# Cross-attention and a routed feed-forward layer: the output projection of every chunk in plain f32, delta scaled on ScalarE, and a new order around the last chunk

## The chip, the cores and the metric

The kernel runs on one core of one Trainium2 chip. The metric is the device time of one execution in microseconds (us). Engines by name: TensorE (PE; its weight loads are PEld), VectorE (DVE), ScalarE (ACT), GpSimd (POOL) and SyncE (SP), which here only issues transfers.

## What is computed

```
h = layernorm(x)                                # 2048 tokens x 256
q, k, v = h @ Wq.T + bq, ctx @ Wk.T + bk, ctx @ Wv.T + bv     # 16 heads of 16
p = exp(clip(q.k / 4)) with masked keys at exp(-50), normalised over 64 keys
delta = layernorm(rs * ((p @ v) @ Wo.T + bo)) * gamma + beta
x = x + delta
h2 = layernorm(x)
top 2 of 8 experts by softmax(h2 @ gate_w.T), weights normalised to sum 1
x + sum_e weight_e * gelu(h2 @ wd_e.T + bd_e) @ wu_e.T + gelu(h2 @ ws_d.T + bs_d) @ ws_u.T + biases
```

Inputs, weights and output are f32. There are 32 batches of 64 tokens, each with 64 context tokens.

## The kernel before

The program is written engine by engine: each engine has its own block, in which every instruction and every wait on a semaphore stands in the order in which the engine takes it. Nothing is scheduled by a planner, so an instruction that waits holds back all that stands behind it on its engine.

**Attention.** The tokens are cut into 8 chunks of 256 (`NCH`, chunk number `c`), and each engine's `attend(c)` is its share of one pass. In pass `c` TensorE makes the scores of the chunk in two halves (`scores`, 8 matmuls each), the keys and queries of the next chunk, weighs the values (`weigh`), projects the attention result of the chunk before (`project_out(c - 1)`), makes the next chunk's values, weighs the rest, sums the denominators and transposes the tokens of chunk `c + 2`. ScalarE takes the exponentials and copies queries (`take_q`), keys (`take_k`) and values (`take_v`) out of PSUM; VectorE caps the exponentials (`cap`), divides (`divide`), and takes the projected result (`take_delta`) with its statistics (`delta_stats`); GpSimd makes the small coefficients (`coef_delta`, `coef_y`, `coef_x`), adds beta to x (`add_beta`) and makes remainders.

Most products are made from rounded parts: an operand `w` is split into `w_hi` (rounded, type fp32r) and `w_lo` (the remainder), and three matmuls hi·hi, hi·lo and lo·hi stand for one in f32. Each rounded matmul is one instruction in the profile; a plain f32 matmul is two. For the projection ScalarE rounds the attention result `ctxn` into `ctxn_hi` (`round_attention`, L610), and GpSimd subtracts to get `ctxn_lo` (`rest_of_attention`, L1124). The last chunk is projected in plain f32 already (`project_last_out`).

**Delta.** `add_delta(c)` on VectorE subtracts the mean and multiplies by gamma (L858), then multiplies by the row's coefficient and adds x (L864), each in two instructions of 128x256; `y_stats` follows. Which chunk's delta is added in which pass is the table `DELTA_IN`.

**Mixture.** The tokens then go through in 4 groups of 512 (`NG`, group number `g`), and each engine's `mix(g)` is its share: four down-projections (`down`), routing (`choose` and `combine` on VectorE), the combine weights transposed (`combine_to_rows`) and broadcast (`broadcast_combine`), `weigh_experts` on VectorE, rounding on ScalarE (`gc_hi`, L726), remainders (`gc_lo`: three of four tiles on VectorE, L1006, the third on GpSimd, L1215), and the up-projections (`shared_up` L516, `experts_up` L525: 48 matmuls a group, the last 16 with `gc_lo`). Lines L266 and L525 are the helpers through which nearly all matmuls go, so the tiles' names tell them apart.

In the names of the profile, `h2t_hi` and `h2t_lo` are the parts of the transposed normalised tokens before the mixture, `p_sb` the capped exponentials, `parts` the routing weights, `g_sb` the activated down-projections.

## Time and profile before

| | |
|---|---|
| median of 3 runs | 182.9 us (182.25 to 183.2) |
| the profiled execution | 182.81 us, of which the span is 181.0 us |
| TensorE busy | 162.5 us (90%), mean granted clock 0.989 |
| VectorE, ScalarE, GpSimd busy | 139.7, 118.3 and 81.9 us |

The span goes from the first to the last instruction; 1.8 us of the profiled execution lie outside it. A share of busy time is a mean over stages: the attention passes, the transition from the last pass to the first group, and the groups have different limits, so the stages are to be read one by one.

### The profile page before, as it was taken

To read this page: it belongs to the slowest core of one execution; us is meant where nothing else is said; L and a number is where in the kernel's file an instruction comes from. 1 tells how busy PE (TensorE), PEld (TensorE's weight loads), DVE (VectorE), ACT (ScalarE), POOL (GpSimd) and SP (SyncE) were. 2 spreads that over 40 slices of the span, in tenths; PEclk is the share of its full clock that TensorE was granted. 3 is DMA by queue.
4 is the path that set the end of the run, shared out by engine and by line. 5 is a ranking of instruction groups with operands and counts; after the bars stand their busy time and mean duration, and the time that the engine had idled before them with its cause. 6 is when DMAs were issued, how large, how long until landed. Compare 5 with 4: busy or idle time off the path is not lost.

```text
span 181.0 us, 4444 instructions
## 1 busy us (share of the span) xinstructions
PE 162.5 (90%) x1712; PEld 136.3 (75%) x1712; DVE 139.7 (77%) x394; ACT 118.3 (65%) x260; POOL 81.9 (45%) x128
## 2 busy tenths in 40 slices
PE   0799989999998999989997797869999999999991
PEld 0587759989797898978986475549986987796890
DVE  0828868799899798977976778999899972884752
ACT  3068679998887889787986484439086728705700
POOL 2361571285796867868975034273222400230110
PEclk9999999999999999999999999996999999999999
DMA  5959530020100200000000000000030002003003
GB/s 190 360 174 313 217 126 5 0 62 0 62 2 4 58 4 4 0 0 5 5 0 4 0 0 0 0 4 2 0 116 4 0 29 87 4 0 116 0 2 118
DMA packets 7135, 9.39 MB, mean 52 GB/s; under 512 B 625, under 2 KB 5194, under 8 KB 7114
## 3 DMA queue, kind: packets, MB, share of 16 engines
q1 hardware_dynamic: 6826, 8.58, 14.0%
q10 hardware_dynamic: 288, 0.52, 0.9%
q8 instruction: 13, 0.21, 0.5%
q14 instruction: 8, 0.07, 0.1%
HBM read 7.01 MB, written 2.10 MB: 50 GB/s over the span
## 4 chain that ended last, share of the span: by engine, by line
PE 60%; DVE 16%; POOL 11%; ACT 5%; issue 3%; DMA 3%; SPq 0%; POOLq 0%
PE bank L266 27%; PE bank L525 14%; PE bank_s L266 13%; PE bank L516 3%; DVE p_sb L814 3%; DMA ctx_sb<-in_ctx_t 3%; ACT qbd L615 2%; DVE y_sb L864 2%; PE bank L276 2%; POOL x_sb L1133 2%; POOL ctx_lo L1118 1%; POOL ctxn_lo L1124 1%; DVE u_sb L858 1%; DVE ctxn L829 1%; ACT e_sb L653 1%
## 5 line engine op out<-in xcount | busy, mean ns | idle before, releaser
L721 ACT ACTIVATE g_sb<-bank_s,const_sb 128x512 f32<-128x512 f32 x16 | 11.0, 686 | 18.6 <-PE bank_s L266 18.5
L814 DVE TENSOR_SCALAR p_sb<-e_sb,e_cap 128x512 f32<-128x512 f32 x32 | 17.6, 580 | 4.8 <-ACT e_sb L653 4.6
L653 ACT ACTIVATE e_sb<-bank_s 128x512 f32<-128x512 f32 x32 | 17.6, 604 | 4.9 <-PE bank_s L266 4.9
L627 ACT ACTIVATE kt_sb<-bank,bk_par,const_sb 128x256 f32<-128x256 f32 x30 | 14.8, 604 | 6.6 <-PE bank L266 6.6
L525 PE MATMUL bank<-wup_hi,gc_hi 128*128 128x256 f32 x64 | 17.4, 305 | 1.4 <-ACT gc_hi L726 1.4
L266 PE MATMUL bank_s<-qbd,kt_sb 64*128 64x128 f32 x256 | 18.6, 285 | 0.0
L266 PEld LDWEIGHTS bank_s<-qbd,kt_sb 64*128 64x128 f32 x256 | 15.5, 187 | 2.5 <-issue 1.8
L615 ACT ACTIVATE qbd<-bank,bq_place,const_sb 128x256 f32<-128x256 f32 x30 | 14.5, 564 | 3.8 <-PE bank L266 3.7
L525 PE MATMUL bank<-wup_lo,gc_hi 128*128 128x256 f32 x64 | 16.9, 301 | 0.0
L1215 POOL TENSOR_TENSOR gc_lo<-g_sb,gc_hi 128x512 fp32r<-128x512 f32 x4 | 5.9, 1480 | 23.4 <-ACT gc_hi L726 23.4
L645 ACT ACTIVATE vbd<-bank 64x128 f32<-64x128 f32 x64 | 13.9, 267 | 2.6 <-PE bank L266 2.3
L525 PEld LDWEIGHTS bank<-wup_hi,gc_hi 128*128 128x128 f32 x64 | 13.2, 207 | 1.6 <-ACT gc_hi L726 1.5
L1118 POOL TENSOR_TENSOR ctx_lo<-ctx_sb,ctx_hi 128x512 fp32r<-128x512 f32 x6 | 7.7, 1286 | 12.8 <-DVE ctx_hi L801 12.8
L266 PE MATMUL bank_s<-h2t_hi,wdn_hi 128*128 128x512 f32 x32 | 13.2, 412 | 0.0
L525 PEld LDWEIGHTS bank<-wup_lo,gc_hi 128*128 128x128 f32 x64 | 13.2, 206 | 0.0
L726 ACT ACTIVATE gc_hi<-g_sb 128x512 fp32r<-128x512 f32 x16 | 9.8, 630 | 4.6 <-DVE g_sb L1000 4.6
L1124 POOL TENSOR_TENSOR ctxn_lo<-ctxn,ctxn_hi 128x512 fp32r<-128x512 f32 x7 | 9.4, 1345 | 7.4 <-ACT ctxn_hi L610 7.0
L266 PE MATMUL bank_s<-h2t_hi,wdn_lo 128*128 128x512 f32 x32 | 12.6, 395 | 0.0
L266 PE MATMUL bank_s<-h2t_lo,wdn_hi 128*128 128x512 f32 x32 | 12.6, 394 | 0.0
L266 PE MATMUL bank<-p_sb,vbd 128*32 128x64 f32 x512 | 10.8, 222 | 1.8 <-DVE p_sb L814 1.8
L1006 DVE TENSOR_TENSOR gc_lo<-g_sb,gc_hi 128x512 fp32r<-128x512 f32 x12 | 11.9, 1048 | 0.0
L266 PEld LDWEIGHTS bank<-p_sb,vbd 128*32 128x32 f32 x512 | 8.0, 109 | 4.9 <-issue 2.5
(166 smaller groups left out, 485.6 us busy)
## 6 DMA issues: line engine op xcount, KB each, us to landing
ctx_sb<-in_ctx_t SPq DMA_DIRECT2D x8, 256.0 KB, 2.7
out_y<-y_sb SPq DMA_DIRECT2D x8, 256.0 KB, 2.3
x_sb<-in_x SPq DMA_DIRECT2D x1, 1024.0 KB, 6.5
x_sb<-in_x SPq DMA_DIRECT2D x2, 256.0 KB, 4.5
x_sb<-in_x SPq DMA_DIRECT2D x1, 512.0 KB, 6.8
wdn_sb<-in_wdn SPq DMA_DIRECT2D x1, 512.0 KB
wup_sb<-in_wup SPq DMA_DIRECT2D x1, 512.0 KB
bgb_sb<-in_rows_bgb SPq DMA_DIRECT2D x1, 384.0 KB, 5.9
```

Of the source, the lines that this page charges most:

```text
L266: return nc.tensor.matmul(o, w, m, start=first, stop=last)
L525: return nc.tensor.matmul(o, w, m, start=False, stop=last, skip_group_check=True)
L615: done = nc.scalar.activation(qbd[:, slot, hf, j, :], src, ACT.Identity, bias=bq_place[:, hf, j:j + 1], scale=place[:, j:j + 1])
L627: done = nc.scalar.activation(kt_sb[:, hf, :, par, :], src.rearrange("p (b s) -> p b s", s=S), ACT.Identity, bias=bk_par[:, hf, par:par + ...
L645: done = nc.scalar.activation(vbd[S * par:S * par + S, c % 2, 2 * g + n, :, par, :], src.rearrange("p (q d) -> p q d", d=HD), ACT.Copy)
L653: nc.scalar.activation(e_sb[:, b % 2, :].rearrange("p (h r q) -> p r h q", h=KT, r=2), src[:, b % 2], ACT.Exp, scale=SCORE_SCALE).then_inc ...
L721: nc.scalar.activation(g_sb[:, m, :], b_d[m % 2][:, :], ACT.Gelu, bias=vec_sb[:, C_BD + m:C_BD + m + 1]).then_inc(g_ready, 1)
L726: nc.scalar.activation(gc_hi[:, m, :], g_sb[:, m, :], ACT.Copy).then_inc(gc_hi_ready, 1)
L814: V.tensor_scalar(p_sb[:, b, :, :, :].rearrange("p h j s -> p (h j s)"), e_sb[:, b % 2, :], e_cap[:, bass.ds(c * BPC + b, 1)], E_LO, ALU.m ...
L1006: V.tensor_tensor(gc_lo[:, m, :], g_sb[:, m, :], gc_hi[:, m, :].bitcast(f32), ALU.subtract).then_inc(gc_lo_ready, 1)
L1118: G.tensor_tensor(ctx_lo[:, c % 2, :, :], ctx_sb[:, c % 2, :, :], ctx_hi[:, c % 2, :, :].bitcast(f32), ALU.subtract).then_inc(ctx_lo_ready, 1)
L1124: G.tensor_tensor(ctxn_lo[:, :, :], ctxn[:, :, :], ctxn_hi[:, :, :].bitcast(f32), ALU.subtract).then_inc(ctxn_lo_ready, 1)
```

## The change

- `project_out` is plain f32 for every chunk: four matmuls with `ctxn` and `wo_sb`, in place of twelve. `round_attention`, `rest_of_attention` and the split of Wo go.
- `scale_delta` on ScalarE computes `y * coef + (-mean * coef)` in place; VectorE's `add_delta` is left with two operations of 128x512 (times gamma, plus x). GpSimd makes the product `nmc_d` of negated mean and coefficient, one small instruction more per chunk.
- `take_v` copies in four instructions per chunk, not eight, each twice as large.
- The second half of the scores stands before the weighing; the third and fourth exponential wait for `p_sb`, so that `e_sb` is free.
- The third tile's `gc_lo` goes from GpSimd to VectorE.
- GpSimd's pass has another order: `add_beta` first, `rest_of_ctx` just before `coef_delta`.
- Around the last pass and the first group the order is new on all engines: the delta of chunk 4 is added in pass 7, that of chunk 5 in the first group, those of 6 and 7 in the second.
- Six plain f32 matmuls of a zeroed tile stand at TensorE's start (`WARM`).

```
-DELTA_IN = {3: 0, 4: 1, 5: 2, 6: 3}
+DELTA_IN = {3: 0, 4: 1, 5: 2, 6: 3, 7: 4}
...
             def project_out(c):
-                pe.wait_ge(ctxn_hi_ready, c + 1)
+                pe.wait_ge(ctxn_ready, c + 1)
...
-                for t in range(TPC):
-                    o, tok = b_o[:, t * H:(t + 1) * H], slice(t * P, (t + 1) * P)
-                    for k in range(KT):
-                        matmul(o, ctxn_hi[:, k, tok], wo_hi[:, k, :], k == 0, False)
-                        matmul(o, ctxn_hi[:, k, tok], wo_lo[:, k, :], False, False)
-                    if t == 0:
-                        pe.wait_ge(ctxn_lo_ready, c + 1)
-                    for k in range(KT):
-                        done = matmul(o, ctxn_lo[:, k, tok], wo_hi[:, k, :], False, k == KT - 1)
...
                 else:
                     transpose_h2(0)
+                    transpose_h2(1)
+                scores(c, 2)
                 pe.wait_ge(vbd_ready, c + 1)
                 weigh(c, 0)
                 weigh(c, 1)
-                scores(2, c % 2)
-                if not nxt:
-                    transpose_h2(1)
                 if c:
                     project_out(c - 1)
...
-                combine_to_rows(g)
+                if g:
+                    combine_to_rows(g)
                 down(g, 2)
+                if g == 0:
+                    combine_to_rows(g)
...
+            pe.wait_ge(warm_set, 1)
+            for n in range(WARM):
+                matmul(b_pv[:, 0:CH], dent[:, 0:P], dent[:, :])
...
+            def scale_delta(c):
+                act.wait_ge(coef_o, c + 1)
+                for t in range(TPC):
+                    n = c * TPC + t
+                    done = nc.scalar.activation(tile(y_sb, c, t), tile(y_sb, c, t), ACT.Identity,
+                                                bias=nmc_d[:, n:n + 1], scale=coef_d[:, n:n + 1])
+                done.then_inc(u_ready, 1)
...
             def add_delta(c):
...
                 dve.wait_ge(u_ready, c + 1)
-                for t in range(TPC):
-                    n = bass.ds(c * TPC + t, 1)
-                    done = V.scalar_tensor_tensor(tile(y_sb, c, t), u_sb[:, t, :], coef_d[:, n],
-                                                  tile(x_sb, c, t), ALU.mult, ALU.add)
-                done.then_inc(y_ready, 1)
+                rows = chunk(y_sb, c).rearrange("p (t d) -> p t d", d=H)
+                V.tensor_tensor(rows, rows, gamma_sb.unsqueeze(1).broadcast_to([P, TPC, H]),
+                                ALU.mult).then_inc(weighed_delta, 1)
+                dve.wait_ge(weighed_delta, c + 1)
+                V.tensor_tensor(chunk(y_sb, c), chunk(y_sb, c), chunk(x_sb, c), ALU.add).then_inc(y_ready, 1)
...
-                for m in (0, 1, 3):
+                for m in range(PM):
                     rest_of_weighed(g, m)
```

What moves on the engines is seen best in the program's order. TensorE, second pass (`attend(1)`), from the weighing to the end of the projection's first half (128 tokens; the same five rows follow for the other half), before:

```order
L266 MATMUL bank<-p_sb,vbd 32x64 x16
L266 MATMUL bank_s<-qbd,kt_sb 128x128 x8
L266 MATMUL bank<-wo_hi,ctxn_hi 128x256
L266 MATMUL bank<-wo_lo,ctxn_hi 128x256
L266 MATMUL bank<-wo_hi,ctxn_hi 128x256
L266 MATMUL bank<-wo_lo,ctxn_hi 128x256
L266 MATMUL bank<-wo_hi,ctxn_lo 128x256 x2
```

and now, where the scores stand ahead of the weighing and the projection (`wo_sb,ctxn`) is four plain matmuls, with the first two of the values' matmuls behind it:

```order
L263 MATMUL bank_s<-qbd,kt_sb 128x128 x8
L263 MATMUL bank<-p_sb,vbd 32x64 x16
L263 MATMUL bank<-wo_sb,ctxn 128x256 x4
L263 MATMUL bank<-wv_hi,ctx_hi 128x256
L263 MATMUL bank<-wv_lo,ctx_hi 128x256
```

The second scores have changed places with the first weighing, and ten rows of projection, for both halves of the tokens, have become one.

VectorE, last pass (`attend(7)`), from the end of chunk 6's division to the start of chunk 7's, before:

```order
L833 TENSOR_TENSOR ctxn<-bank,ctxn 128x512
L814 TENSOR_SCALAR p_sb<-e_sb,e_cap 128x512 x2
L938 TENSOR_TENSOR h2t_lo<-bank,h2t_hi 128x2x256
L814 TENSOR_SCALAR p_sb<-e_sb,e_cap 128x512 x2
L938 TENSOR_TENSOR h2t_lo<-bank,h2t_hi 128x2x256
L837 TENSOR_TENSOR y_sb<-bank,wobv_sb 128x512
L845 BN_STATS sto<-y_sb 128x6 x2
L850 BN_AGGR mvo<-sto 128x2 x2
L820 STREAM_TRANSPOSE dent<-bank 128x256
```

and now:

```order
L834 TENSOR_TENSOR ctxn<-bank,ctxn 128x512
L815 TENSOR_SCALAR p_sb<-e_sb,e_cap 128x512 x2
L936 TENSOR_TENSOR h2t_lo<-bank,h2t_hi 128x2x256 x2
L815 TENSOR_SCALAR p_sb<-e_sb,e_cap 128x512 x2
L858 TENSOR_TENSOR y_sb<-y_sb,bgb_sb 128x512
L861 TENSOR_TENSOR y_sb<-y_sb,x_sb 128x512
L838 TENSOR_TENSOR y_sb<-bank,wobv_sb 128x512
L866 BN_STATS st<-y_sb 128x6 x2
L872 BN_AGGR mv<-st 128x2 x2
L846 BN_STATS sto<-y_sb 128x6 x2
L851 BN_AGGR mvo<-sto 128x2 x2
L821 STREAM_TRANSPOSE dent<-bank 128x256
```

Both splits (`h2t_lo`) stand together ahead of the second pair of caps, and the delta of chunk 4 (L858, L861) with its statistics (L866, L872) has come in front of the division.

VectorE, first group (`mix(0)`), from the end of the routing to the first weighted tile, before:

```order
L858 SCALAR_TENSOR_TENSOR u_sb<-y_sb,mean_o,bgb_sb 128x256 x2
L864 SCALAR_TENSOR_TENSOR y_sb<-u_sb,coef_d,x_sb 128x256 x2
L871 BN_STATS st<-y_sb 128x6 x2
L877 BN_AGGR mv<-st 128x2 x2
L938 TENSOR_TENSOR h2t_lo<-bank,h2t_hi 128x2x256 x2
L837 TENSOR_TENSOR y_sb<-bank,wobv_sb 128x512
L845 BN_STATS sto<-y_sb 128x6 x2
L850 BN_AGGR mvo<-sto 128x2 x2
L858 SCALAR_TENSOR_TENSOR u_sb<-y_sb,mean_o,bgb_sb 128x256 x2
L864 SCALAR_TENSOR_TENSOR y_sb<-u_sb,coef_d,x_sb 128x256 x2
L871 BN_STATS st<-y_sb 128x6 x2
L877 BN_AGGR mv<-st 128x2 x2
```

and now:

```order
L838 TENSOR_TENSOR y_sb<-bank,wobv_sb 128x512
L936 TENSOR_TENSOR h2t_lo<-bank,h2t_hi 128x2x256 x2
L858 TENSOR_TENSOR y_sb<-y_sb,bgb_sb 128x512
L861 TENSOR_TENSOR y_sb<-y_sb,x_sb 128x512
L866 BN_STATS st<-y_sb 128x6 x2
L872 BN_AGGR mv<-st 128x2 x2
L846 BN_STATS sto<-y_sb 128x6 x2
L851 BN_AGGR mvo<-sto 128x2 x2
L998 TENSOR_TENSOR g_sb<-g_sb,bank 128x512 x2
```

Two deltas with their statistics have become one, which stands behind the splits; `take_delta` of the last chunk (`wobv_sb`) has gone to the front.

## Rows read from the trace of the kernel before

**Rows 1.** The page: span, busy times, and the chain that ended last.

```profile
span 181.0 us, 4444 instructions
...
PE 162.5 (90%) x1712; PEld 136.3 (75%) x1712; DVE 139.7 (77%) x394; ACT 118.3 (65%) x260; POOL 81.9 (45%) x128
...
PE 60%; DVE 16%; POOL 11%; ACT 5%; issue 3%; DMA 3%; SPq 0%; POOLq 0%
```

**Rows 2.** Windows: length; PE, PEld, DVE, ACT, POOL busy; granted clock; DMA share; GB/s.

```profile
26.79:37.74 10.95, 10.95 (x165) 9.59 (x165) 9.10 (x25) 10.75 (x31) 3.15 (x5) 1.00 0.02 4
26.79:93.89 67.10, 65.65 (x982) 57.27 (x981) 57.99 (x141) 59.34 (x152) 46.41 (x68) 1.00 0.05 14
93.89:121.97 28.08, 22.05 (x212) 16.37 (x208) 22.77 (x71) 15.21 (x29) 11.54 (x22) 1.00 0.01 1
121.97:129.49 7.52, 7.52 (x49) 7.52 (x50) 6.91 (x30) 4.39 (x8) 2.87 (x4) 0.77 0.00 1
140.20:146.14 5.94, 5.94 (x49) 5.94 (x50) 5.43 (x25) 3.59 (x7) 2.56 (x2) 1.00 0.00 0
146.00:162.66 16.66, 16.66 (x108) 13.95 (x107) 11.27 (x38) 8.51 (x14) 2.55 (x2) 1.00 0.10 32
```

**Rows 3.** TensorE's waits: us in total, times, longest.

```profile
PE bank L266 <- DVE h2t_lo L938: 2.1, 2, 1.4
PE bank L266 <- DVE p_sb L814: 1.8, 2, 1.2
PE bank L266 <- POOL ctxn_lo L1124: 1.4, 2, 0.9
PE bank L525 <- ACT gc_hi L726: 1.4, 1, 1.4
PE bank L484 <- DVE parts L989: 1.3, 1, 1.3
```

**Rows 4.** TensorE's timeline, start: start us, duration us, instructions.

```profile
5.88 3.75 PE L266 MATMUL bank<-ctx_sb,wk_sb 128*128 128x256 f32 x8 [5.88 <-DMA ctx_sb<-in_ctx_t]
...
13.73 1.89 PE L266 MATMUL bank<-ctx_sb,wk_sb 128*128 128x256 f32 x8
```

**Rows 5.** VectorE's timeline, start.

```profile
0.85 0.27 DVE L1039 MEMSET dent<- 128x256 f32 x1 [0.85 <-PEq L1306]
...
6.49 1.45 DVE L1054 TENSOR_SCALAR h_sb<-x_sb,mv,rstd 128x256 f32<-128x256 f32 x2
```

**Rows 6.** TensorE's timeline: the second chunk's projection and the last chunk's.

```profile
32.66 0.39 PE L266 MATMUL bank<-wo_hi,ctxn_hi 128*128 128x256 f32 x1
32.88 0.28 PE L266 MATMUL bank<-wo_lo,ctxn_hi 128*128 128x256 f32 x1
...
34.18 0.28 PE L266 MATMUL bank<-wv_hi,ctx_hi 128*128 128x256 f32 x1
...
108.31 1.89 PE L266 MATMUL bank<-wo_sb,ctxn 128*128 128x256 f32 x8
110.04 1.04 PE L458 MATMUL bank<-const_sb,h_sb 128*128 128x128 f32 x8
```

**Rows 7.** Groups of instructions: busy us, mean ns, idle before.

```profile
L645 ACT ACTIVATE vbd<-bank 64x128 f32<-64x128 f32 x64 | 13.9, 267 | 2.6 <-PE bank L266 2.3
L1006 DVE TENSOR_TENSOR gc_lo<-g_sb,gc_hi 128x512 fp32r<-128x512 f32 x12 | 11.9, 1048 | 0.0
L726 ACT ACTIVATE gc_hi<-g_sb 128x512 fp32r<-128x512 f32 x16 | 9.8, 630 | 4.6 <-DVE g_sb L1000 4.6
L595 ACT ACTIVATE h_sb<-x_sb,nmr,rstd 128x256 f32<-128x256 f32 x14 | 7.6, 600 | 0.0
```

**Rows 8.** Timelines of VectorE and TensorE: the fourth pass, and a delta alone.

```profile
62.53 0.68 DVE L794 TENSOR_TENSOR ht_lo<-bank,ht_hi 128x512 fp32r<-128x512 f32 x1
63.38 0.33 PE L266 MATMUL bank<-ht_hi,wq_hi 128*128 128x256 f32 x1
64.83 1.90 DVE L864 SCALAR_TENSOR_TENSOR y_sb<-u_sb,coef_d,x_sb 128x256 f32<-128x256 f32 x2
113.14 0.88 DVE L864 SCALAR_TENSOR_TENSOR y_sb<-u_sb,coef_d,x_sb 128x256 f32<-128x256 f32 x2
```

More of the change, by code:

```diff
@@ L345, in values, with scores @@
                     done.then_inc(v_psum, 1)
-            def scores(b0, slot):
+            def scores(c, b0):
+                if b0:
+                    pe.wait_ge(e_ready, BPC * c + b0)
                 for b in (b0, b0 + 1):
@@ L407, in attend @@
                     pe.wait_ge(k0_ready, 2)
-                scores(0, c % 2)
+                scores(c, 0)
                 if c == 0:
@@ L544, in mix @@
                 if g == 0:
[L545 removed]
+                    project_out(NCH - 1)
                 if nxt:
@@ L661, in attend @@
                 exp(c, 1)
-                if c:
-                    round_attention(c - 1)
+                if not nxt:
+                    take_h2t(0)
+                    take_h2t(1)
                 if 0 < c < NCH - 2:
@@ L921, in attend @@
                 if last:
-                    split_h2t(1)
+                    add_delta(DELTA_IN[c])
                 if c:
                     take_delta(c - 1)
+                if last:
+                    y_stats(DELTA_IN[c])
+                if c:
                     delta_stats(c - 1)
@@ L1009, in mix @@
             def mix(g):
-                nxt, after = g < NG - 1, g < NG - 2
+                nxt = g < NG - 1
                 if g == 0:
                     combine(0)
+                    take_delta(NCH - 1)
                 else:
@@ L1015, in mix @@
                     write(2 * g - 1)
-                if after:
-                    add_delta(2 * g + 4)
-                    y_stats(2 * g + 4)
+                if g == 1:
+                    add_delta(6)
+                    y_stats(6)
                 if nxt:
```

125 lines of the change are left out of this document (51 added, 74 removed).

## The prediction

> **What bounds the kernel now.** I read the page first. TensorE is busy 162.5 us of a span of 181.0, and the chain that ended last runs on it for 60% of the time, with 16% on VectorE and 11% on GpSimd [rows 1]. A share of 90% is an average, so I read the stages next [rows 2]. In the attention loop a clean pass takes 10.95 us, in which TensorE is busy 10.95: there every TensorE instruction added or removed is paid in full. The six passes from 26.79 to 93.89 take 67.10 us with TensorE busy 65.65, so 1.45 us are waits. From the scores of the last chunk (93.89) to the first expert-up matmul (121.97) lie 28.08 us, in which TensorE is busy only 22.05 and VectorE 22.77: neither is full, they wait for each other in turns. From there on the mixture is TensorE's again (16.66 us of 16.66 in one group). The chain of the two stages is thus not the same, and the change touches both. The list of TensorE's waits says where its idle time lies: 5.88 us for the first transfer [rows 4], and [rows 3] 2.1 for the low halves of the transposed tokens, 1.4 for the remainder that GpSimd makes of the attention result, 1.4 for the first rounded weighted tile, 1.3 for the routing parts. The last two lie in the 28 us of the transition, and most of the low halves and of the 1.8 us for capped probabilities too.
>
> **The first microseconds.** The first eight instructions of the keys take 3.75 us, the same eight on the next chunk 1.89 [rows 4]: a factor of two, which is that of the two levels of TensorE's clock (1.2 and 2.4 GHz), after an engine that had stood idle for 5.88 us. (The column of the granted clock shows 1.00 there, so the durations have to tell it.) The change puts six plain f32 matmuls, twelve instructions, ahead of them. They need only the tile that VectorE zeroes, at 0.85 + 0.27 = 1.12 us [rows 5]. At the slow price of 3.75/8 = 0.47 us at most, twelve end by 1.12 + 5.6 = 6.7, so they delay the keys by 0.8 us at most; if the clock rises after some 3.7 us of work as before, eight are slow and four fast, and they end at 5.8, under the wait for the transfer (5.88). The keys then cost 1.89 in place of 3.75. Gain: 1.86 at best, 1.86 − 0.8 = 1.1 at worst. What could be late next is the first token tile, normalised by 6.49 + 1.45 = 7.94 [rows 5]; the keys end at about 7.8 and half the values stand ahead of the transposes, so it isn't. I take **−1.5**.
>
> **The projection.** Before, a chunk's three products run from 32.66 to 34.18 = 1.52 us: twelve matmuls at 0.12, and 0.10 more for the first after a plain f32 one (0.22 from first to second) [rows 6]. The trace also holds the new form: the last chunk's projection is already plain, eight instructions from 108.31 to 110.04 = 1.73 us [rows 6]. The values behind it now take the 0.10 of the switch. So each of seven chunks costs 1.73 + 0.10 − 1.52 = +0.31 us, and TensorE has no cover for it in the six full passes: 6 × 0.31 = +1.9; the seventh lies in the transition and is counted there. Were the plain form's row short by the 0.2 by which its modelled duration (1.89) exceeds its spacing, the six would cost +3.1. A rule stands against this edit. The Trainium skill (FP8 and Floating Point Precision, TensorE Precision Notes) gives a true FP32 matmul four passes through the array, and TensorE: Matmul & The Clock Gate (Back-to-back issue gap) gives N/2.4 + 2.5 ns for a pass when warm, 109 ns for 256 columns. By these an estimate for plain f32 is 16 passes = 1.74 us against 12 = 1.31, +0.43 per chunk; the row has the same price for the plain form and 0.12 for a rounded pass, so its difference is smaller. By the pages the six passes would lose 2.6 in place of 1.9, and the forecast would be 0.7 higher.
>
> What the plain form removes is a chain: rounding on ScalarE (seven at about 0.63 us, the price of the same shape in [rows 7]), the subtraction on GpSimd, and TensorE's wait for it. The stalls are 1.4 us in two places [rows 3]. Taken with the windows: −1.45, I take **−1.5**. GpSimd's order also changes: it adds beta and makes coefficients while VectorE is still early in the pass, and comes to the context's remainder afterwards. It is busy 46.4 of 67.1 us before and loses seven subtractions, so that stays covered; if it did not, the keys of the next chunk would wait. The six passes: **+1.9 − 1.5 = +0.4**.
>
> **Scores ahead of the weighing, V in four pieces, delta scaled on ScalarE.** The second scores now need the first two exponentials instead of sitting behind the weighing. The 24 matmuls of keys and queries lie between, 24 × 0.12 = 2.9 us, so in a full pass the wait is nothing. In the first pass the wait for capped probabilities (part of the 1.8 us in [rows 3]) may shrink, as one rounding and one GpSimd subtraction are gone: **−0.2** (0 to −0.5). ScalarE loses four of eight small copies of 0.27 us per chunk, the others double in length, and it gains two scalings of 0.60 (the price of the same form, [rows 7]): 4 × 0.27 less at most, 1.2 more, and 0.63 less for the rounding, about level. It is busy 59.3 of 67.1 us; hidden by TensorE, worth up to 0.3 us a pass if that cover were gone. VectorE's four operations with a scalar operand (a pair at 0.88 when nothing collides, at 1.90 when something does, [rows 8]) become two of 128x512, nearest row 0.68 [rows 8]. VectorE gains slack of some 0.5 us a pass; TensorE hides that.
>
> **The transition.** Here is most of the change. (a) The fifth chunk's delta and its statistics move from behind the routing to VectorE's time before the last division, where it waits for TensorE; (b) both halves of the transposed tokens are made and split before the third exponential; (c) the sixth chunk's delta goes behind the last chunk's `take_delta` and the splits; (d) the combine's transposes come after the third down-projection. Count from 93.89. VectorE's work before the first weighted tile is its 22.77 us, less the second weighted tile, which already lies inside the stretch (0.7 at the price of 128x512 in [rows 8]), less two deltas that shrink from about 1.75 to 1.3 (two pairs at 0.88, then two operations near 0.65; 0.9 in all): 21.2. To this come 0.6 for the first rounding on ScalarE [rows 7], and I allow 0.3 for the wait in the routing, where GpSimd makes an exponential: 22.1. TensorE's work is 22.05 + 0.31 = 22.4. Both engines would fit in 22.4; as they still hand over to each other some four times I add 0.5: 22.9 in place of 28.08, **−5.2**. Bounds: 22.4 (−5.7), and no gain (+0.3) if the waits only move. What is late next is VectorE, with the deltas and two sets of statistics ahead of the weighing.
>
> **The clock in the first experts.** The first group's 48 expert-up matmuls take 7.52 us at a mean granted clock of 0.77, the next group's 5.94 at 1.00 [rows 2]. The drop follows a stretch in which TensorE stood idle for 6.0 of 28.08 us. With about 0.5 us of idle left I expect no drop: 7.52 − 5.94 = **−1.6** (bound: 0).
>
> **The third remainder** moves from GpSimd to VectorE, one tile of 128x512 per group. VectorE's three took 1.05 each on average, against 0.68 for a subtraction of that shape elsewhere [rows 7, 8]. If GpSimd's own remainder beside them was what stretched them, four now take 2.7 where three took 3.1; if not, 4.2. They are needed behind 32 matmuls of 0.12, 3.9 us after the start: hidden, 0. If they were late the price would be up to one remainder, 0.7 per group; the range of the transition holds that.
>
> **Sum** against the profiled execution's 182.81 us, which is 0.09 below the median of the runs: 182.81 − 1.5 − 0.2 + 0.4 − 5.2 − 1.6 = **174.7 us**.
>
> **The rivals.**
> *The clock falls all the same* in the first experts, since the chip's own reading of what is idle is not mine. For it: it fell once, at just this place. Against it: in the six passes, with 1.45 us of waits in 67.1, it stayed at 1.00 [rows 2]. 174.7 + 1.6 = 176.3.
> *VectorE's queue keeps half of the wait.* It carries the last division, the routing and two statistics one behind the other, and any wait in it stops the rest. The transition gives 2.6 in place of 5.2: 177.3.
> *The reorder does nothing* and TensorE waits as long as before, elsewhere: 28.08 + 0.31, with the clock as before: 174.7 + 5.5 + 1.6 = 181.8.
> *Slower than before: VectorE and GpSimd collide in the full passes.* The queries start 0.17 us after VectorE's remainder of the tokens ends (62.53 + 0.68 = 63.21 against 63.38) [rows 8]. An operation that collides with one of GpSimd's costs VectorE 1.0 more (the pair at 1.90 against 0.88). GpSimd now begins each pass with the addition of beta, just where the remainder is made. One collision per pass costs 1.0 − 0.17 = 0.8, six cost 5.0: 179.7, still faster. Slower begins where the six lose 183.8 − 174.7 = 9.1, that is with 1.5 + 0.17 = 1.7 us of collisions per pass; with two collisions ahead of the remainder, 6 × 1.85 = 11.1: 185.8. Against it: before, with GpSimd busy 46.4 of 67.1 us, TensorE never waited for that remainder [rows 2, 3]. The Trainium skill has the mechanism (SBUF — State Buffer, Who interferes with whom): VectorE with two SBUF inputs contends with a GpSimd instruction that reads SBUF, and the remainder has one input in PSUM.
>
> **How the numbers follow.** The forecast 0.52; the clock 0.16; half the wait kept 0.17; nothing gained 0.05; collisions 0.05, of which 0.03 slower; the rest for what I have not seen. A measurement here tells about 0.5% (0.9 us) from no change; all cases but the last two are faster by far more: faster 0.93, same 0.03, slower 0.04. The forecast's own bounds are 182.81 − 1.86 − 0.5 − 0.2 − 5.7 − 1.6 = 172.95 below and, with the worse start and price of the projection, 174.7 + 0.4 + 1.2 = 176.3 above. The range reaches to the case of half the wait: 172.9 to 177.8.
>
> **What would show it.** The first keys at about 1.9 us and the first scores near 14.1; passes of 11.26 us without a wait for GpSimd; eight instructions in 1.73 us for each projection; 22.9 us from the last scores to the first expert-up matmul; 48 matmuls in 5.94 at a clock of 1.00; groups of 16.7 as before. Passes of 12 us with TensorE waiting for VectorE or ScalarE would make it wrong, and so would over 2 us of idle in the transition.

## The result and the profile after

The changed kernel takes **172.69 us** (median of 4 runs, 171.92 to 172.99) against 182.57 us of the kernel before on the same chip: ratio 0.9449, 95% interval 0.9404 to 0.9494. That is 9.9 us less, where 8.1 were forecast, and 0.2 us below the low end of the range. The profiled executions are 182.81 and 172.51 us.

The page of the changed kernel, where [rows 1] stand for before:

```profile
span 170.7 us, 4371 instructions
...
PE 164.6 (96%) x1696; PEld 137.3 (80%) x1696; DVE 132.6 (78%) x381; ACT 121.1 (71%) x237; POOL 66.5 (39%) x124
...
PE 80%; DVE 13%; ACT 2%; issue 2%; POOL 1%; POOLq 0%
```

TensorE is busy 2.1 us longer, and the span is 10.3 us shorter. The windows, against [rows 2] (length; busy times; clock): the first pass, the six passes behind it, the transition, the first group's 48 expert matmuls, and the two groups behind.

```profile
13.93:24.84 10.91, 10.34 (x141) 7.70 (x140) 8.13 (x21) 7.75 (x16) 6.04 (x7) 1.00 0.61 210
24.84:91.77 66.93, 66.93 (x958) 57.63 (x957) 55.67 (x134) 59.47 (x128) 37.78 (x67) 1.00 0.06 16
91.77:114.43 22.66, 21.84 (x208) 16.40 (x205) 21.43 (x67) 16.23 (x29) 9.11 (x21) 1.00 0.01 2
114.43:120.19 5.76, 5.76 (x49) 5.76 (x49) 5.33 (x24) 5.74 (x11) 3.10 (x5) 1.00 0.00 0
120.19:153.18 32.99, 32.99 (x214) 27.70 (x213) 26.54 (x93) 19.60 (x34) 4.72 (x10) 1.00 0.10 33
```

TensorE's waits, against [rows 3]:

```profile
PE bank L263 <- DVE dent L1039: 1.2, 1, 1.2
PE bank L263 <- DVE p_sb L815: 0.5, 2, 0.3
...
PE bank_s L263 <- ACT e_sb L639: 0.3, 1, 0.3
...
PE bank L508 <- ACT gc_hi L721: 0.2, 1, 0.2
```

The waits for `h2t_lo`, `ctxn_lo` and `parts` are gone. By the stages of the two spans (181.0 and 170.7):

| stage | before | after | measured | forecast |
|---|---|---|---|---|
| up to the first scores | 15.55 | 13.93 | −1.62 | −1.5 |
| first pass | 11.24 | 10.91 | −0.33 | −0.2 |
| six passes | 67.10 | 66.93 | −0.17 | +0.4 |
| transition | 28.08 | 22.66 | −5.42 | −5.2 |
| first group's 48 expert matmuls | 7.36 | 5.76 | −1.60 | −1.6 |
| rest of the mixture to the last write | 48.47 | 47.97 | −0.50 | 0 |
| last write to the end | 3.2 | 2.5 | −0.7 | 0 |

The 7.36 us are the 48 matmuls alone; the window of 7.52 in [rows 2] reaches 0.16 us beyond them.

### The profile page after: what moved, and what is told of

The parts are those of the page before. It is cut to its first block, busy times and chain, and to the rows that moved or that the text cites. A ratio compares the mean times of both kernels' runs of the same rounds, so it can differ in the third digit from the quotient of the medians.

```text
span 170.7 us, 4371 instructions
## 1 busy us (share of the span) xinstructions
PE 164.6 (96%) x1696; PEld 137.3 (80%) x1696; DVE 132.6 (78%) x381; ACT 121.1 (71%) x237; POOL 66.5 (39%) x124
## 4 chain that ended last, share of the span: by engine, by line
PE 80%; DVE 13%; ACT 2%; issue 2%; POOL 1%; POOLq 0%
PE bank L263 42%; PE bank_s L263 17%; PE bank L508 14%; PE bank L499 3%; DVE p_sb L815 3%; PE bank L273 3%; DVE h2t_lo L936 1%; PE bank L441 1%; DVE ctxn L830 1%; DVE y_sb L861 1%; DVE ctxn L834 1%; DVE sto L846 1%; ACT qbd L599 1%; DVE y_sb L858 1%; DVE st L866 1%
## 5 line engine op out<-in xcount | busy, mean ns | idle before, releaser
L815 DVE TENSOR_SCALAR p_sb<-e_sb,e_cap 128x512 f32<-128x512 f32 x32 | 20.0, 646 | 4.5 <-ACT e_sb L639 4.4
L599 ACT ACTIVATE qbd<-bank,bq_place,const_sb 128x256 f32<-128x256 f32 x30 | 14.5, 563 | 6.0 <-PE bank L263 5.9
L508 PE MATMUL bank<-wup_hi,gc_hi 128*128 128x256 f32 x64 | 15.8, 287 | 0.2 <-ACT gc_hi L721 0.2
L263 PE MATMUL bank<-wo_sb,ctxn 128*128 128x256 f32 x64 | 15.8, 390 | 0.0
L508 PE MATMUL bank<-wup_lo,gc_hi 128*128 128x256 f32 x64 | 15.2, 279 | 0.0
L1153 POOL TENSOR_SCALAR ve<-mv 128x2 f32<-128x2 f32 x8 | 1.5, 191 | 33.3 <-DVE mv L872 33.3
L629 ACT ACTIVATE vbd<-bank 64x256 f32<-64x256 f32 x32 | 12.1, 378 | 2.4 <-PE bank L263 2.1
L263 PEld LDWEIGHTS bank<-wo_sb,ctxn 128*128 128x128 f32 x64 | 11.6, 189 | 2.0
L1207 POOL TENSOR_TENSOR e<-base_e,dl 128x4 f32<-128x4 f32 x4 | 4.0, 1006 | 21.5 <-DVE dl L948 21.5
L508 PEld LDWEIGHTS bank<-wup_hi,gc_hi 128*128 128x128 f32 x64 | 12.0, 188 | 0.4 <-ACT gc_hi L721 0.3
L998 DVE TENSOR_TENSOR g_sb<-g_sb,bank 128x512 f32<-128x512 f32 x10 | 6.4, 678 | 7.0 <-PE bank_s L263 3.1
```

What stands on the lines that cost most here:

```text
L263: return nc.tensor.matmul(o, w, m, start=first, stop=last)
L508: return nc.tensor.matmul(o, w, m, start=False, stop=last, skip_group_check=True)
L599: done = nc.scalar.activation(qbd[:, slot, hf, j, :], src, ACT.Identity, bias=bq_place[:, hf, j:j + 1], scale=place[:, j:j + 1])
L629: done = nc.scalar.activation(to[S * par:S * par + S, n, par], src[S * n:S * n + S, par], ACT.Copy)
L815: V.tensor_scalar(p_sb[:, b, :, :, :].rearrange("p h j s -> p (h j s)"), e_sb[:, b % 2, :], e_cap[:, bass.ds(c * BPC + b, 1)], E_LO, ALU.m ...
L998: V.tensor_tensor(g_sb[:, m, :], g_sb[:, m, :], b_bc_of[g][m][:, :], ALU.mult).then_inc(gc_ready, 1)
```

## The experiments

Labels with a_ are edits of the changed kernel, with b_ of the kernel before. The six passes and the transition are read from each run's profile; the ratio is to the kernel before on the same chip.

| run | median us | ratio (95% interval) | six passes | transition |
|---|---|---|---|---|
| changed kernel | 172.69 | 0.9449 (0.9404 to 0.9494) | 66.93 | 22.66 |
| a_nowarm | 174.17 | 0.9526 (0.9471 to 0.9580) | 66.96 | 22.66 |
| b_warm | 181.0 | 0.9865 (0.9795 to 0.9935) | 67.11 | 28.08 |
| b_plain | 181.34 | 0.9910 (0.9873 to 0.9947) | 67.01 | 28.05 |
| a_threeprod | 172.55 | 0.9413 (0.9359 to 0.9467) | 65.23 | 24.17 |
| b_poolorder | 184.46 | 1.0095 (1.0061 to 1.0130) | 68.90 | 28.08 |
| a_dvescale | 173.63 | 0.9493 (0.9465 to 0.9521) | 66.96 | 23.32 |
| a_three_dve | 177.18 | 0.9693 (0.9646 to 0.9740) | 68.88 | 24.81 |
| a_delta4 | 174.54 | 0.9534 (0.9491 to 0.9578) | 66.94 | 24.68 |
| a_split | 173.21 | 0.9457 (0.9413 to 0.9501) | 66.96 | 23.54 |
| a_scores | 174.28 | 0.9527 (0.9500 to 0.9554) | 66.98 | 23.92 |
| a_gclo | 172.83 | 0.9451 (0.9422 to 0.9479) | 66.97 | 22.67 |
| a_off32 | 172.83 | 0.9440 (0.9413 to 0.9467) | 66.91 | 22.67 |
| b_align | 182.65 | 0.9980 (0.9957 to 1.0004) | 67.10 | 28.07 |
| a_pad | 172.17 | 0.9422 (0.9388 to 0.9455) | 66.95 | 22.66 |
| b_pad | 183.3 | 1.0015 (0.9985 to 1.0046) | 67.08 | 28.05 |
| a_mix | 171.11 | 0.9344 (0.9304 to 0.9383) | 65.21 | 23.29 |
| a_best | 170.85 | 0.9318 (0.9287 to 0.9349) | 65.63 | 21.78 |
| a_best64 | 170.15 | 0.9298 (0.9269 to 0.9328) | 65.66 | 21.78 |

### The start

`a_nowarm` drops the six matmuls; `b_warm` puts them into the kernel before and changes nothing else.

```
-            for n in range(WARM):
-                matmul(b_pv[:, 0:CH], dent[:, 0:P], dent[:, :])
```

> The changed kernel without the six plain matmuls at TensorE's start; nothing else differs. Theory (a sum of separate terms): the keys cost 3.75 us again in place of 1.89 and start at 5.9 in place of 6.3, so the first scores come at 15.5 in place of 13.9 and everything behind is as in the changed kernel: 172.7 + 1.6 = 174.3 us, the first experts still at a clock of 1.00. Rival (the early matmuls also keep the clock up later): the first experts take 7.5 us again, 175.9. Rival (the later engines absorb it): under +0.5.

> The kernel before with the six plain matmuls at TensorE's start as its only change. Theory: first scores 1.6 us earlier and everything behind unchanged: 182.57 - 1.6 = 181.0. Rival (absorbed by a later wait): under 0.5 us of gain. Rival (it changes the clock in the first experts): 1.6 more, 179.4.

Without them the first scores start at 15.41 us in place of 13.93, all later stages are the same to 0.03 us, and the median is 1.5 us higher. In the kernel before they bring 15.55 down to 13.49, and the first experts there still take 7.35 us at a mean clock of 0.77. So the term stands alone and does nothing for the clock later. TensorE's timeline at the start, of the changed kernel and then of `b_warm`:

```profile
1.18 5.33 PE L263 MATMUL bank<-dent 128*128 128x256 f32 x12 [1.18 <-DVE dent L1039]
6.34 1.89 PE L263 MATMUL bank<-ctx_sb,wk_sb 128*128 128x256 f32 x8
```

```profile
1.18 4.33 PE L266 MATMUL bank<-dent 128*128 128x256 f32 x12 [1.18 <-DVE dent L1042]
5.83 1.97 PE L266 MATMUL bank<-ctx_sb,wk_sb 128*128 128x256 f32 x8 [0.32 <-DMA ctx_sb<-in_ctx_t]
```

Against [rows 4] the keys cost half (1.89 us in place of 3.75). The same twelve instructions took 5.33 in one execution and 4.33 in the other; by these durations the clock rose at another moment. With that, and with the landing of the transfer, the first scores moved between 13.5 and 14.5 us over the traces of the runs that have them: of a difference between two single executions up to 1.0 us can be chance.

### The form of the projection, GpSimd's order and delta's scaling

`b_plain` puts the plain form into the kernel before (rounding, remainder and the split of Wo gone); `a_threeprod` puts the three products back into the changed kernel for the first seven chunks.

```
-                pe.wait_ge(ctxn_hi_ready, c + 1)
+                pe.wait_ge(ctxn_ready, c + 1)
```

> The kernel before with the plain f32 projection for every chunk as its only change. Theory A (price only, stalls elsewhere): passes of 11.25 with the stalls kept, +1.9: 184.4. Theory B (the projection's chain was the stall): six passes in 66.9 in place of 67.1, 182.4. In both the transition stays near 28 us and the first experts at a clock near 0.77. If the mixture's faster matmuls come from the tiles that are gone from SBUF, the 48 expert matmuls take 5.85 here in place of 5.95.

> The changed kernel with the projection of the first seven chunks in three products of rounded parts again (rounding on ScalarE behind the second exponential, subtraction first in GpSimd's pass); the rest of the change stays. Theory A (the plain form is a pure price, the stalls went with the new order of GpSimd and the scores): passes of 10.94 us, seven times 0.31 less, 170.5. Theory B (the plain form bought the end of the stalls): passes without a stall 10.94, but two or more of them 12 again, TensorE waiting for ctxn_lo, 172.3 to 173. What the mixture gained stays in both unless it hangs on which tiles lie where in SBUF: then the 48 expert matmuls take 5.95 again in place of 5.85.

In the passes both theories are half right. `b_plain` has passes of 11.26 and no stall: six in 67.01. `a_threeprod` has passes of 10.95 and no stall either: 65.23. So each of two edits removes the stall by itself, and with the new order in place the plain form is a price of 0.31 a pass. The price comes back elsewhere, which neither theory had whole: the first pass is 0.33 longer wherever three products are (11.24 against 10.91, in either pair of kernels; Wo's split lies there), and the transition of `a_threeprod` 1.51. (In the trace of `b_plain`, 0.8 us shorter than that of the kernel before, 0.7 are the end of the run, below, and 0.33 the first pass, against a start 0.33 later.) TensorE, VectorE and GpSimd in the transition of `a_threeprod`:

```profile
104.29 1.99 PE L266 MATMUL bank<-wo_sb,ctxn 128*128 128x256 f32 x8 [1.39 <-DVE ctxn L858]
```

```profile
95.45 2.80 DVE L839 TENSOR_SCALAR p_sb<-e_sb,e_cap 128x512 f32<-128x512 f32 x2
```

```profile
93.87 1.28 POOL L1149 TENSOR_TENSOR ctxn_lo<-ctxn,ctxn_hi 128x512 fp32r<-128x512 f32 x1 [1.52 <-ACT ctxn_hi L616]
95.23 2.74 POOL L1158 TENSOR_TENSOR x_sb<-x_sb,bgb_sb 128x512 f32<-128x512 f32 x2
```

The remainder delays the additions of beta, these then meet VectorE's third and fourth capping (2.80 us for a pair that takes 0.87 alone), and the last division comes 1.39 late. Six passes −1.70, first pass +0.33, transition +1.51: +0.14 in all, and the medians are 172.55 and 172.69. In this kernel the plain form is worth nothing, in either direction.

What was the stall, then? In the kernel before, GpSimd's waits and timeline show its queue, which [rows 3] do not:

```profile
POOL ctx_lo L1118 <- DVE ctx_hi L801: 12.8, 6, 3.3
```

```profile
54.82 1.28 POOL L1124 TENSOR_TENSOR ctxn_lo<-ctxn,ctxn_hi 128x512 fp32r<-128x512 f32 x1
```

```profile
55.01 0.28 PE L266 MATMUL bank<-wo_lo,ctxn_hi 128*128 128x256 f32 x1
56.15 0.50 PE L266 MATMUL bank<-wo_hi,ctxn_lo 128*128 128x256 f32 x2 [0.85 <-POOL ctxn_lo L1124]
```

The remainder of the context stood second in GpSimd's pass, but VectorE rounds the context only after the fourth capping; 12.8 us went into waiting for it, with the rest of the pass queued behind. `b_poolorder` gives the kernel before the new order of GpSimd and nothing else.

```
-                if c < NCH - 2:
-                    rest_of_ctx(c + 2)
...
+                    add_beta(c - 1)
...
-                if c:
-                    add_beta(c - 1)
...
+                if 0 < c < NCH - 2:
+                    rest_of_ctx(c + 2)
                 if c:
                     coef_delta(c - 1)
```

> The kernel before with GpSimd's new order alone: the remainder of the context behind the addition of beta and the coefficients, not ahead of them; the projection stays in three products. Theory: in the kernel before GpSimd stood 12.8 us in six waits for the rounded context with all of its pass behind it, and so ctxn_lo came late twice; with the new order no pass is longer than 10.95: 182.7 - 2.1 = 180.6. Rival (the stall comes from GpSimd's amount of work, not its order): two passes near 12 us stay, 182.7.

The theory fell by 3.9 us: the wait for `ctxn_lo` is gone, but three passes take 11.73, 12.23 and 12.23, and TensorE waits 0.41 to 0.56 for `p_sb` and 0.3 for `ht_lo` in each. A window of two such passes, and VectorE beside GpSimd in one:

```profile
60.00:72.00 12.00, 11.15 (x168) 9.63 (x164) 11.76 (x23) 9.71 (x24) 8.03 (x12) 1.00 0.09 23
```

```profile
65.47 2.93 DVE L858 SCALAR_TENSOR_TENSOR u_sb<-y_sb,mean_o,bgb_sb 128x256 f32<-128x256 f32 x2
```

```profile
65.34 1.34 POOL L1133 TENSOR_TENSOR x_sb<-x_sb,bgb_sb 128x512 f32<-128x512 f32 x1
```

VectorE is full (11.76 of 12): a pair of 0.88 takes 2.93 beside GpSimd's additions. This is the prediction's slower rival in the main, found in another kernel: it had named only the wait for the tokens' remainder (`ht_lo`), and that for `p_sb` is the longer one. The Trainium skill (SBUF — State Buffer, Who interferes with whom) says that a VectorE instruction with two SBUF inputs contends with a GpSimd instruction that reads SBUF; this pair has two, and the trace agrees. Two runs ask what spares the changed kernel: `a_dvescale` gives delta's scaling back to VectorE, `a_three_dve` does that on top of `a_threeprod`.

```
-                    scale_delta(c - 2)
...
+                    done = V.scalar_tensor_tensor(tile(y_sb, c, t), u_sb[:, t, :], coef_d[:, n],
+                                                  tile(x_sb, c, t), ALU.mult, ALU.add)
```

> The changed kernel with delta's scaling back on VectorE (two pairs of 128x256 operations with a scalar operand, as before), ScalarE's two scalings per chunk gone. In the kernel before with GpSimd's new order alone such a pair took 2.93 us beside GpSimd's addition of beta, VectorE was busy 63.8 of 66 us and three passes took 12.2. Theory (the relief of VectorE is what lets GpSimd's new order stand): passes longer than 11.25, TensorE waiting for p_sb or ht_lo, and a longer transition: 174 to 177. Rival (with the plain projection GpSimd has no ctxn_lo, so the collisions don't add up): passes of 11.25, the transition longer by the 0.9 that the two deltas cost more: 173.6.

> The changed kernel with three products for the first seven chunks and with delta's scaling back on VectorE (two pairs of operations per chunk), ScalarE's two gone; the mixture's tiles kept where the changed kernel has them, modulo 128 bytes. Theory (the relief of VectorE lets GpSimd's new order stand beside three products): passes of 12.2 us from the fifth on, TensorE waiting for p_sb and ht_lo, as in the kernel before with GpSimd's order alone; 176 or more. Rival (the new place of the second scores suffices): passes of 10.95, and only a longer transition: 173.5.

With the plain form the rival held: passes of 11.25, transition +0.66. With three products the theory held: passes of 11.74, 12.20 and 12.22, VectorE busy 11.92 of one of them.

```profile
66.56:78.76 12.20, 11.35 (x166) 9.62 (x165) 11.92 (x25) 9.53 (x22) 8.17 (x12) 1.00 0.01 1
```

```profile
68.47 0.83 PE L266 MATMUL bank<-p_sb,vbd 128*32 128x64 f32 x32 [0.54 <-DVE p_sb L825]
73.76 0.35 PE L266 MATMUL bank<-ht_hi,wq_hi 128*128 128x256 f32 x1 [0.31 <-DVE ht_lo L805]
```

Six passes under GpSimd's new order:

| | scaling on VectorE | scaling on ScalarE |
|---|---|---|
| three products | 68.88 | 65.23 |
| plain f32 | 66.96 | 66.93 |

The edits are no sum: VectorE needs one relief, either the scaling gone from it or the three products gone from beside it. The plain form takes away at once the remainder on GpSimd, the rounding on ScalarE and the division's wait for that remainder; which of them relieves VectorE no run parts. The new place of the second scores does not do it, as `a_three_dve` has it too.

### The transition

`a_delta4` puts the delta of chunk 4 and its statistics back behind the routing; `a_split` makes and splits the second half of the transposed tokens late again; `a_scores` puts the second scores back behind the weighing.

```
-DELTA_IN = {3: 0, 4: 1, 5: 2, 6: 3, 7: 4}
+DELTA_IN = {3: 0, 4: 1, 5: 2, 6: 3}
...
                     combine(0)
+                    add_delta(4)
+                    y_stats(4)
```

> The changed kernel with the delta of chunk 4 and its statistics back behind the routing, in the first group. Theory (VectorE's queue sets the transition): the two operations and the statistics, 2.4 us, leave the time in which VectorE waited for nothing and stand ahead of the first weighted tile: first experts 1.5 to 2.4 us later, and with that much idle the clock may fall in them (1.6 more): 174.2 to 176.7. Rival (TensorE bounds it): under +0.5.

```
-                    split_h2t(1)
                 elif c in DELTA_IN:
...
                 if last:
+                    split_h2t(1)
                     add_delta(DELTA_IN[c])
```

> The changed kernel with the second half of the transposed tokens made and split behind the third and fourth exponential again. Theory: TensorE comes to the gates about 1 us before the low half is there, and VectorE is 0.5 later with the rest: +1 to +2, 173.7 to 174.7, the wait named h2t_lo, and the clock perhaps lower in the first experts. Rival (hidden under the projection): under +0.3.

```
-                scores(c, 2)
                 pe.wait_ge(vbd_ready, c + 1)
                 weigh(c, 0)
                 weigh(c, 1)
+                scores(c, 2)
```

> The changed kernel with the second half of the scores behind the weighing of the first, as before. Theory (only the last pass feels it, where no keys and queries stand between): the third and fourth exponential start 0.6 to 1.2 us later there, and VectorE with them: +0.5 to +1.0, 173.2 to 173.7, passes of 11.25 unchanged. Rival (it is the new place that keeps VectorE ahead in the passes): passes above 11.25 and 174 or more.

The three cost 2.0, 0.9 and 1.3 us of transition. In `a_delta4` and `a_scores` the new waits of TensorE are:

```profile
111.83 0.46 PE L263 MATMUL bank<-h2t_hi,wsg_hi 128*72 128x512 f32 x1 [1.66 <-DVE h2t_lo L932]
116.37 0.39 PE L508 MATMUL bank<-wup_hi,gc_hi 128*128 128x256 f32 x1 [0.33 <-ACT gc_hi L721]
```

```profile
95.26 0.43 PE L263 MATMUL bank<-p_sb,vbd 128*32 128x64 f32 x16 [0.80 <-DVE p_sb L815]
96.58 0.43 PE L263 MATMUL bank<-p_sb,vbd 128*32 128x64 f32 x16 [0.89 <-DVE p_sb L815]
```

In these two the undone move makes VectorE late, and TensorE pays at the next place that asks for it; `a_scores` cost more than the 0.5 to 1.0 expected. `a_split` missed its own mechanism: no wait for `h2t_lo` appears; ScalarE's exponentials come later (the wait for `e_sb` grows from 0.30 to 0.74), and it cost less than expected. None brings the lower clock back: the first experts take 5.75 to 5.76 us in all three, though TensorE was idle 2.6 of 24.67 us in `a_delta4` (22.07 busy) and 1.5 in `a_split`. Some 6.0 us of idle had been there before. That much idle time does not bring the lower clock by itself, though: `b_poolorder` has the very transition of the kernel before (28.08 us, TensorE busy 22.05), and its profiled execution runs the first experts at 1.00:

```profile
96.08:124.16 28.08, 22.05 (x213) 16.36 (x209) 22.92 (x73) 14.99 (x27) 11.89 (x23) 1.00 0.00 1
124.16:130.22 6.06, 6.06 (x49) 5.92 (x50) 5.64 (x22) 4.39 (x8) 2.86 (x4) 1.00 0.00 1
```

Of its ten executions the four with a mean granted clock of 0.986 to 0.988 took 185.2 to 185.6 us, the six with 0.994 to 0.997 took 183.4 to 184.6. What decides the level there stays open.

### The missed 1.2 us

The expert matmuls stand 117.7 ns apart in the changed kernel, 119.7 to 120.0 before (31 steps, from the second matmul with `gc_hi` to the first with `gc_lo`). `a_gclo` puts the third remainder back on GpSimd. `a_off32` and `b_align` add one unused tile of 8 bytes a partition, which moves the tiles of the mixture by 32 bytes.

```
-                for m in range(PM):
+                for m in (0, 1, 3):
                     rest_of_weighed(g, m)
```

```
+        pad = sb("pad", [P, TPC])
         h2_sb = sb("h2_sb", [P, TPG, H])
```

> The changed kernel with the third remainder of the weighted tiles back on GpSimd (one subtraction per group), nothing else. In all kernels with it there, 32 expert matmuls with gc_hi stand 119.7 to 120.0 ns apart, in all others 117.7 to 118.0. Theory (GpSimd's subtraction beside them costs the matmuls their 2 ns): 119.8 ns here, 48 matmuls in 5.85 in place of 5.76 us, VectorE's three remainders 3.0 us again, 0.4 us more in all: 173.1. Rival (the 2 ns come from where the tiles lie or from how the program is laid out): 118 ns, 172.7.

> The changed kernel with one unused tile of 8 bytes a partition ahead of h2_sb, which moves all tiles of the mixture by 32 bytes: gc_hi, gc_lo, h2t_hi and h2t_lo then start at an odd multiple of 32 bytes, as in the kernel before, where they start at a multiple of 64 in the changed one. Theory (the place sets the pace): the expert matmuls 119.7 to 120.0 ns apart in place of 117.7, 48 of them in 5.85 us, each group some 0.15 longer, 173.1 to 173.3. Rival (it was u_sb, the work of other engines, or chance): 117.7 and 172.7.

> The kernel before with the same unused tile at the same place, which there brings the mixture's tiles to multiples of 64 bytes. Theory: 117.7 ns in place of 119.7, 48 matmuls of a group in 5.76, 0.3 to 0.5 us less in all. Rival (something else in the changed kernel): 119.7, no difference.

`a_gclo` has 117.7 to 117.8 in the groups without a wait: GpSimd is not the cause. It costs time for a reason that its expectation did not have: in the first group TensorE is through with `gc_hi` before GpSimd, busy with delta's coefficients until then, has made its remainder, and that group gets 0.4 us longer.

```profile
116.65 1.62 POOL L1214 TENSOR_TENSOR gc_lo<-g_sb,gc_hi 128x512 fp32r<-128x512 f32 x1
117.99 0.28 PE L509 MATMUL bank<-wup_lo,gc_hi 128*128 128x256 f32 x1
118.41 1.77 PE L509 MATMUL bank<-wup_hi,gc_lo 128*128 128x256 f32 x13
```

`b_align` has 117.7 too, with nothing else changed. One group in the kernel before and in `b_align`, first matmul with `gc_hi` to first with `gc_lo`, and the windows of the second and third group:

```profile
140.13 0.39 PE L525 MATMUL bank<-wup_hi,gc_hi 128*128 128x256 f32 x1
...
144.07 0.40 PE L525 MATMUL bank<-wup_hi,gc_lo 128*128 128x256 f32 x2
```

```profile
139.54 0.39 PE L526 MATMUL bank<-wup_hi,gc_hi 128*128 128x256 f32 x1
...
143.41 0.40 PE L526 MATMUL bank<-wup_hi,gc_lo 128*128 128x256 f32 x2
```

```profile
129.33:162.66 33.33, 33.33 (x214) 27.94 (x213) 27.08 (x87) 18.99 (x32) 7.68 (x12) 1.00 0.10 32
```

```profile
128.79:161.79 33.00, 33.00 (x214) 27.77 (x213) 26.99 (x87) 18.99 (x32) 7.68 (x12) 1.00 0.10 33
```

3.94 us against 3.87, and 33.33 against 33.00 (the changed kernel: 32.99). From the last expert matmul of the first group to the last write `b_align` takes 47.98 us, where the kernel before has 48.47 and the changed one 47.97: that is the whole 0.50, and it is where the tiles lie. The total's ratio, 0.9980 with an interval up to 1.0004, can't show it; the windows do. The rule in my expectation (multiples of 64 bytes) fell with `a_off32`, which has 117.7 as well and only 0.18 more in the two groups. By the sizes of the tiles `gc_hi` starts at 96 modulo 128 bytes in all kernels with 119.7 to 120.0 (the kernel before, b_warm, b_plain, b_poolorder, b_pad, a_dvescale), at 0 in the others, at 32 in `a_off32`, and at 64 in `a_best64`, which has 118.5 to 118.7. That is an order seen, no mechanism shown; and one group each in `a_threeprod` and `a_mix` ran at 113.3 and one in `a_off32` at 116.8, which nothing here explains.

For the end of the run, `a_pad` and `b_pad` add 24 tiny instructions to GpSimd's program.

```
+            for n in range(24):
+                G.memset(veo[:, :], 0.0).then_inc(p_veo, 1)
+                pool.wait_ge(p_veo, NCH + 1 + n)
```

> The changed kernel with 24 further tiny instructions on GpSimd behind its last exponential, where it has nothing else to do. In every kernel so far whose instruction queue number 14 shows 8 packets the end takes 3.2 to 3.6 us, in every one with 6 or 7 it takes 2.5 to 2.6. Theory (a fetch of GpSimd's program at the end): 8 or more packets and 3.2 to 3.5 us here, 173.4. Rival (chance, or tied to something else in the kernels without the change): 2.5.

> The kernel before with 24 tiny instructions on GpSimd ahead of its last remainder, in idle time of 9.3 us. Theory (the packet beside the last output transfer is a fetch of GpSimd's program, and its moment follows from how much program is left): the packet moves out of the last 3 us, the end takes 2.5 in place of 3.2 us, 182.2. Rival (another engine's fetch, or the tiny instructions don't move it): 3.2, 182.9.

`a_pad` ends 2.6 us after the last write, and `b_pad` 3.2: the count of packets says nothing (`a_best64` has 8 and 2.5), and GpSimd's program is not it. The cause lies nearer. The last 5.5 us of the kernel before (GB/s in 40 slices, and the instruction queue in this window), and the last 5.2 of the changed one:

```profile
GB/s 0 0 0 0 0 0 0 0 0 0 0 0 0 0 0 0 141 335 350 357 357 305 60 127 350 395 335 320 291 67 22 22 22 15 0 0 0 0 0 0
...
q14 instruction: 1, 0.01, 0.7%
```

```profile
GB/s 0 0 0 0 0 0 0 0 0 0 0 0 0 0 0 0 0 0 0 0 173 339 362 347 347 331 119 63 323 362 362 323 347 221 16 0 0 0 0 0
```

Before, one packet of instructions lies beside the output's last transfer, and that transfer ends in a row of slices at 15 to 22 GB/s; SyncE waits 2.4 us for it, against 1.8 after. The five runs with such a packet there (the kernel before, b_warm, b_poolorder, b_align, b_pad) end after 3.2 to 3.6 us, every other run after 2.5 to 2.6. Whose instructions these are, and why the changed kernel has none there, stays open.

### A faster version

`a_mix` has three products for chunks 0 to 5 and the plain form for 6 and 7, which are projected in the transition. `a_best` also moves the last two additions of beta into the pass before the last. `a_best64` also starts every tile at a multiple of 64 bytes.

```
+                if c == NCH - 1:
+                    project_plain(c - 1)
+                elif c:
+                    project_out(c - 1)
```

```
+                if c == NCH - 2:
+                    add_beta(c)
+                    add_beta(c + 1)
```

> The changed kernel with three products for the projection of chunks 0 to 5 and the plain f32 form only for chunks 6 and 7 (those that lie in the transition). The form with three products for seven chunks had passes of 10.95 us without a stall, but lost 1.5 in the transition, where VectorE's capping took 2.80 us beside GpSimd's subtraction. Theory: both gains together: passes of 10.95, the transition at 22.7, the first pass 0.3 longer: 172.7 - 1.9 + 0.3 = 171.1. Rival (the transition is bound by VectorE counted from an earlier point, and eats what the passes give): 172.5.

> The kernel with three products for chunks 0 to 5 and plain f32 for chunks 6 and 7 (171.1 us), and the last two additions of beta on GpSimd moved from the last pass to the one before it. Theory: the capping of the last pass, stretched from 0.87 to 1.89 us beside them, takes 0.87 again, and TensorE's 1.24 us of idle time at the transition's start shrink to some 0.3: 170.2. Rival (the collisions only move to the pass before, where VectorE has 2.7 us of slack in 66, and stall it): 171 or more.

> The fastest kernel so far (three products for chunks 0 to 5, plain f32 for 6 and 7, additions of beta out of the last pass; 170.85 us) with every tile of SBUF at a multiple of 64 bytes, those of the attention too (they start at an odd multiple of 32 in both kernels). Theory: the 36 rounded matmuls of keys, queries and values in a pass stand 2 ns closer, 0.07 a pass, and the projection's too: passes of 10.85, 0.6 us less in all, 170.2. Rival (only the mixture's long row of matmuls without other waits shows it): passes of 10.95, no difference.

`a_mix` came out at 171.11, as forecast, but in part by luck: its transition is 23.29, not 22.7, as the capping there took 2.53 us beside the additions of beta, and its stages give 0.8 us less than the changed kernel (−1.72 in the six passes, +0.33 in the first, +0.63), where the medians give 1.6. `a_best` takes that away (transition 21.78, its idle time 0.16) and pays 0.4 in the pass before: 1.1 less by its stages, 0.3 by the medians. `a_best64` gave the passes nothing (10.96); its median is the lowest of all, 170.15, but its six runs (169.6 to 171.01) lie where those of `a_best` do (169.57 to 171.05). The fastest version is thus `a_best`, with or without it: 1.8 to 2.5 us under the changed kernel. The window of its transition:

```profile
91.13:112.93 21.80, 21.64 (x208) 16.36 (x205) 20.67 (x70) 15.97 (x29) 7.15 (x22) 1.00 0.01 2
```

## Why the prediction was wrong

**The step that failed** is the sum's silence about the rest of the mixture and the end. "Groups of 16.7 as before" stood in it, and nothing for the output. Measured are −0.50 (placement of the tiles, shown by `b_align`) and −0.7 (the last transfer; the packet beside it is seen, its cause is not). Without these 1.2 the result would lie inside the range. The terms that the sum did have came out within the low bounds that it gave them (−1.62 for −1.86, −0.33 for −0.5, −0.17 for −0.2, −5.42 for −5.7, −1.60 for −1.6), though no working was given for the −0.2 of the six passes, and the stalls in them were mis-sized, below. The miss itself, 0.2 us, is smaller than the spread of the four executions (171.92 to 172.99).

**The start** was right: −1.62 for −1.5, and `a_nowarm` gives it back.

**The projection**: +0.31 per chunk was right (passes of 11.25 for 10.94). The Trainium skill (FP8 and Floating Point Precision, TensorE Precision Notes), with its count of passes, had led to an estimate of +0.43; the measured passes don't agree, and they decide. **The stalls** were mis-sized: taken as their idle time, 1.45, they were worth 2.0 (passes of 12.07 and 11.80 against 10.95). The matmul before the wait and those behind it stand apart too: 55.01 to 56.15 is 1.14 us for a step of 0.12, and the next step is 0.10 longer. The wait was named rightly, and `b_plain` shows that the plain form alone removes it; that the plain form was what it takes was wrong, as the new order beside a relieved VectorE does it too (65.23).

**The first pass** gained 0.33 with the form of the projection, in both pairs of kernels, where 0.2 was forecast; that it comes from the subtraction and rounding saved agrees with this, but no run parts them from the split of Wo.

**The transition** was right in size (−5.42 for −5.2) and in what is late next, VectorE; the three undone moves cost 2.0, 0.9 and 1.3. TensorE is busy 21.84 us and idle 0.8, where I had 22.4 and 0.5. **The clock** stays at 1.00, and −1.60 is the number forecast, of which some 0.1 is the tiles' place (7.36 in the kernel before, 7.29 in `b_align`, at the lower clock). Its reason, the idle time of the transition, is not shown: `b_poolorder` had the same 6.0 us and kept 1.00. So in this step the number was right and the mechanism is open.

**The third remainder** came out as the better bound: four take 2.5 us where three took 3.0, and `a_gclo` costs nothing that the median tells (172.83). Its trace shows what the step had left out: on GpSimd the remainder is late in the first group and costs 0.4 there, so the move was worth that.

**The slower rival** had its mechanism right in the main (VectorE's operations stretched beside GpSimd's additions of beta; the longer wait was for `p_sb`, not for the remainder), and its price of 1.85 a pass was 0.8 to 1.3; what it lacked was its condition, both the three products and the scaling on VectorE.

## What to carry to other kernels

Where two edits each remove the same stall, only a table of both with and without tells what each is worth; here one of them was a pure price that could be taken back in six of eight places. A wait placed early in an engine's queue is paid by all that stands behind it, so look for the longest wait of the engine that is late, not for its busy time; but moving it alone can cost more than it gives, as in `b_poolorder`, whose six passes got 1.8 us longer. And give the last transfer and the stages that the change does not touch a bound in the range: between these two programs they moved by 1.2 us.

## What the runs showed of the hardware that was not expected

- A tile of 8 bytes that nothing uses moved the tiles of the mixture by 32 bytes and changed the pace of rounded 128x256 matmuls from 119.7 or more to 117.7 ns, 0.33 us in two groups.
- One packet on an instruction queue beside a 256 KB output transfer goes with 0.6 to 1.0 us more until it lands (2.4 to 2.8 us of waiting in five traces, against 1.7 to 1.8 in all others).
- VectorE's pair of cappings (one input in SBUF) takes 0.87 us alone and 1.9 to 2.8 beside GpSimd's additions. The Trainium skill (SBUF — State Buffer, Who interferes with whom) counts such an operation with a scalar operand among those that can take the port that VectorE shares with GpSimd, which the rows agree with.
- The same twelve f32 instructions at the start took from 4.3 to 5.5 us over the traces.
- After the same 28.08 us with TensorE busy 22.05 the granted clock of the next 48 matmuls was 0.77 in the kernel before and 1.00 in `b_poolorder`.
